# Order of the work at the seam between the first graph layer and the first attention block

### What is the reference?

```python
# stage 0, last layer; h is the layer's input, x the stage's input
h = leaky_relu((A_norm @ h @ W_gcn[1] + b_gcn[1]) @ W_mlp[1] + b_mlp[1], negative_slope=0.01)
x = x + h
xl = maximum(layernorm(x), 0.0)                    # input of stage 1
# stage 1, block i
y = layernorm(xl) * (1.0 + cond @ s1_w[i] + s1_b[i]) + (cond @ b1_w[i] + b1_b[i])
v = y @ wv[i] + bv[i]; q = y @ wq[i] + bq[i]; k = y @ wk[i] + bk[i]
attn = softmax(q k^T / sqrt(128) + log(edge count)), per head, over existing edges
```

### What was edited?

The first block gets an order of tiles of its own (`n1_first`). Scale and bias of row 0 are multiplied ahead of the last H tile, and `Sa`, `Ba`, `Ta` of row 0 and `Sa`, `Ba` of row 1 now belong to the first layer's tiles; VectorE conditions row 0 ahead of the last leaky step. Value tile 0 comes ahead of row 1's transposes, and each later value tile ahead of the next row's. Statistics of rows 2 and 3 move behind value tile 0 and row 1's low part. The split of the query weight is made in two stages on ScalarE and GpSimd, during the H tiles; the load of the key weight is issued ahead of row 0's high part. The four edge masks move from ahead of the bias split to behind row 3's low part and the query; the diffusion step weights move from behind value tile 0 to behind the last head's probabilities. One of the two mix groups ahead of the block goes inside it, three groups instead of two come ahead of the first query, and the one at head 1 is left out of the first block. Blocks 1 to 3 keep their order.

```diff
+def l1_order(last, first=False):
 
     ln = lambda s, t: [("S" + s, t), ("B" + s, t)]
     scores = lambda h: [("s", h, j) for j in range(NT)]
     PT = lambda h: [("PT", h, m) for m in range(NT)]
-    o = [("Ta", 1)] + ln("a", 2) + ln("a", 3) + [("v", 0), ("v", 1), ("Ta", 2), ("Ta", 3), ("v", 2)]
+    if first:
+        o = [("v", 0), ("Ta", 1)] + ln("a", 2) + [("v", 1), ("Ta", 2)] + ln("a", 3) + [("v", 2), ("Ta", 3)]
+    else:
+        o = [("Ta", 1)] + ln("a", 2) + ln("a", 3) + [("v", 0), ("v", 1), ("Ta", 2), ("Ta", 3), ("v", 2)]
     o += [("q", 0), ("k", 0), ("v", 3)] + scores(0) + [("q", 1), ("k", 1)]
     for h in range(1, HEADS):
...
-                   + [("H", 1, t) for t in range(4)])
+                   + [("H", 1, t) for t in range(3)] + [("Sa", 0), ("Ba", 0), ("H", 1, 3), ("Ta", 0), ("Sa", 1), ("Ba", 1)])
         n0 = Tiles(n0_names, pre.end)
         n0.banks = {n: (j + 4) % RING for n, j in n0.at.items()}
-        ahead = Tiles([("Sa", 0), ("Ba", 0), ("Sa", 1), ("Ba", 1), ("Ta", 0)], n0.end)
...
-            sp.wait_ge(tile_taken, n0.end)
-            sp.dma_start(rows(x_s), x[:]).then_inc(x_stored, 16)
 
...
+                    sp.wait_ge(tile_taken, n0.base + n0.at[("H", 1, NT - 1)] + 1)
+                    sp.dma_start(rows(x_s), x[:]).then_inc(x_stored, 16)
                 load_cond(nxt, 0, i * 2 + 2)
...
                 d = both[:, j, j * P:(j + 1) * P]
                 g.tensor_tensor(d, d, ident[:], ALU.add).then_inc(adj_step, 1)
             low_weight(W1, slot(W1))
-            for t in range(NT + 1):
-                if t < NT:
-                    root_and_mean(ENTRY_X[t], t)
-                if t:
-                    inverse_root(ENTRY_XL[t - 1], t - 1)
+            root_and_mean(ENTRY_X[0], 0)
+            root_and_mean(ENTRY_X[1], 1)
+            inverse_root(ENTRY_XL[0], 0)
+            low_part(W1 + 1, slot(W1 + 1), (0, 1))
+            root_and_mean(ENTRY_X[2], 2)
+            inverse_root(ENTRY_XL[1], 1)
+            root_and_mean(ENTRY_X[3], 3)
+            low_part(W1 + 1, slot(W1 + 1), (2,))
+            inverse_root(ENTRY_XL[2], 2)
+            low_part(W1 + 1, slot(W1 + 1), (3,))
+            inverse_root(ENTRY_XL[3], 3)
 
             def block_lows(i, last):
-                for j in (1, 2, 3, 4):
+                for j in (2, 3, 4) if i == 0 else (1, 2, 3, 4):
                     low_weight(i * 6 + (W1 + j), j % 3)
                 for t in range(NT):
...
             hw(4)
-            for t in range(NT):
+            def adjacent(t):
                 act.wait_ge(adj_step, 2 * t + 2)
                 a.activation(adj[:, t, :], both[:, t, :], ACT.Copy, accum_out=rowsum[:, 0, t:t + 1]).then_inc(row_sums, 1)
+
+            adjacent(0)
+            adjacent(1)
             leak(1, 0)
+            hw(W1 + 1)
             leak(1, 1)
             block_input(0)
+            adjacent(2)
             leak(1, 2)
+            adjacent(3)
             block_input(1)
             leak(1, 3)
+            lw(W1 + 2)
+            high(n0, n0.base, ("Ta", 0), yT_h[:, :, 0:P])
+            block_input(2)
...
-                norm_rows("a", 1)
                 if first:
+                    value(0)
+                    norm_rows("a", 1)
                     block_input(3)
-                lwi(2, b)
-                hwi(1)
-                value(0)
-                hwi(2)
-                value(1)
-                norm_rows("a", 2)
-                norm_rows("a", 3)
-                value(2)
+                    hwi(2)
+                    value(1)
+                    norm_rows("a", 2)
+                    value(2)
+                    norm_rows("a", 3)
+                else:
+                    norm_rows("a", 1)
+                    lwi(2, b)
+                    hwi(1)
+                    value(0)
+                    hwi(2)
+                    value(1)
+                    norm_rows("a", 2)
+                    norm_rows("a", 3)
+                    value(2)
                 query_key(0)
                 value(3)
                 lwi(3, after(("v", NT - 1)))
...
             dve.wait_ge(row_tops, NT)
             v.tensor_scalar(hasedge[:], rowsum[:, 1, :], 1.0, None, ALU.min)
-            for j in range(NT):
+
+            def edge_mask(j):
                 dve.wait_ge(cnt_act, j + 1)
                 v.scalar_tensor_tensor(mask[:, j, :], ln_c[:, j, :], 1.0 / SCALE, mask[:, j, :], ALU.mult, ALU.add)
...
             first_layer_out(2)
+            dve.wait_ge(ct_stored, 32)
+            conditioned(n0, n0.base, "a", 0, ENTRY_XL[0])
+            first_layer_out(3)
+            low(n0, n0.base, ("Ta", 0), HI_AHEAD, yT_l[:, :, 0:P], yT_h[:, :, 0:P])
             first_layer_stats(2)
-            first_layer_out(3)
-            dve.wait_ge(ct_stored, 32)
-            conditioned(ahead, ahead.base, "a", 0, ENTRY_XL[0])
             block_input_stats(1)
-            conditioned(ahead, ahead.base, "a", 1, ENTRY_XL[1])
-            low(ahead, ahead.base, ("Ta", 0), HI_AHEAD, yT_l[:, :, 0:P], yT_h[:, :, 0:P])
+            conditioned(n0, n0.base, "a", 1, ENTRY_XL[1])
             first_layer_stats(3)
-            block_input_stats(2)
 
             def attention_block(i, last, first=False):
...
-                transposed("a", 1)
-                if not first:
+                if first:
+                    value(0)
+                    transposed("a", 1)
+                    block_input_stats(2)
+                    conditioned(T, b, "a", 2, i * 8 + 10)
+                    block_input_stats(3)
+                    value(1)
+                    transposed("a", 2)
+                    conditioned(T, b, "a", 3, i * 8 + 11)
+                    value(2)
+                    transposed("a", 3)
+                    edge_mask(0)
+                    edge_mask(1)
+                else:
+                    transposed("a", 1)
                     split_biases(i)
-                conditioned(T, b, "a", 2, i * 8 + 10)
+                    conditioned(T, b, "a", 2, i * 8 + 10)
+                    conditioned(T, b, "a", 3, i * 8 + 11)
+                    value(0)
+                    value(1)
+                    transposed("a", 2)
+                    transposed("a", 3)
+                    value(2)
+
+                query(0)
                 if first:
-                    block_input_stats(3)
-                conditioned(T, b, "a", 3, i * 8 + 11)
-                value(0)
-                if first:
-                    step_weights()
-                value(1)
-                transposed("a", 2)
-                transposed("a", 3)
-                value(2)
-
-                query(0)
+                    edge_mask(2)
+                    edge_mask(3)
                 key(0)
                 if first:
                     split_cond(1, 1)
...
                 probs_T(HEADS - 1)
+                if first:
+                    step_weights()
                 mean_value(HEADS - 1)
...
 
+            pe.wait_ge(weight_lo, 4)
+            taken(n0, B, ("U", KT - 1))
+            for t in range(NT):
+                if t == NT - 1:
+                    pe.wait_ge(emb_step, 9)
+                    condition(n0, B, "a", 0, 1)
+                tile0(("H", 1, t), [bias_to_rows(3, bias_rows)] + products(hb_h[1], hb_l[1], t, wh[s], wl[s]))
+            transpose_rows(n0, B, "a", 0)
+            condition(n0, B, "a", 1, 1)
+            mix_group(EARLY_SETS, 0)
+
             def attention_block(i, last, mixed_ahead=0):
-                T = n1_last if last else n1
+                T = n1_last if last else n1 if i else n1_first
...
 
-                pe.wait_ge(tile_taken, b - 1)
-                transposes(bank_of(("Ta", 1)), [cols(yp, 1, k) for k in range(KT)]).then_inc(tile_ready, 1)
-                for t in range(2, NT):
-                    condition(T, b, "a", t, i * 2 + 1)
-                pe.wait_ge(tile_taken, b)
+                def first_rows():
+
+                    begin(T, b, ("Ta", 1))
+                    transposes(bank_of(("Ta", 1)), [cols(yp, 1, k) for k in range(KT)]).then_inc(tile_ready, 1)
+
                 w = weight(0)
-                value(0, w)
-                if not mixed_ahead:
+                if i == 0:
+                    taken(n0, n0.base, ("Ta", 0))
+                    value(0, w)
                     mix_in_block(1)
-                value(1, w)
-                transpose_rows(T, b, "a", 2)
-                if not mixed_ahead:
+                    taken(n0, n0.base, ("Ba", 1))
+                    first_rows()
+                    condition(T, b, "a", 2, 1)
+                    value(1, w)
+                    transpose_rows(T, b, "a", 2)
+                    condition(T, b, "a", 3, 1)
+                    value(2, w)
+                    transpose_rows(T, b, "a", 3)
                     mix_in_block(1)
-                transpose_rows(T, b, "a", 3)
-                value(2, w)
+                else:
+                    pe.wait_ge(tile_taken, b - 1)
```

(80 more changed lines are left out.)

### What does the profiler show before the change?

One profiled execution on the slowest core, in us unless ns is written; L12 is line 12 of the kernel. 1 busy time (PEld: TensorE's weight loads), 2 busy tenths in 40 slices (PEclk: granted clock), 3 DMA queues, 4 the chain that ended last, 5 costly groups with the idle time before them and its releaser, 6 DMA issues. The chain is left out here.

```text
span 871.2 us, 13200 instructions
## 1 busy us (share of the span) xinstructions
PE 833.7 (96%) x4222; PEld 633.8 (73%) x4223; DVE 559.8 (64%) x1221; ACT 397.5 (46%) x646; POOL 230.5 (26%) x253
## 2 busy tenths in 40 slices
PE   5999789999889999999999999999999999999998
PEld 3666457767577779777787787787786976688786
DVE  7999987748957675676668576764766665720210
ACT  4999893325345622355423364233663235431200
POOL 4000023208431025502226122334013424422200
PEclk9999999999999999999999999999999999999999
DMA  8989934715516653644634447436367368130100
GB/s 188 204 208 230 259 82 120 179 59 133 160 54 123 183 136 109 149 104 125 165 103 138 113 101 200 94 109 147 104 184 187 120 185 209 50 97 1 49 13 36
DMA packets 59349, 113.42 MB, mean 130 GB/s; under 512 B 4372, under 2 KB 4936, under 8 KB 59292
## 3 DMA queue, kind: packets, MB, share of 16 engines
q1 hardware_dynamic: 42108, 79.00, 38.4%
q10 hardware_dynamic: 17184, 33.69, 11.9%
HBM read 105.33 MB, written 7.34 MB: 129 GB/s over the span
## 5 line engine op out<-in xcount | busy, mean ns | idle before, releaser
L686 POOL TENSOR_TENSOR wl<-wraw,wh 128x512 fp32r<-128x512 f32 x140 | 180.2, 1321 | 386.6 <-ACT wh L764 353.2
L1802 PE MATMUL ring<-ohs,ohd 128*128 128x512 f32 x312 | 79.3, 406 | 6.6 <-DVE ohs L1313 6.5
L1802 PEld LDWEIGHTS ring<-ohs,ohd 128*128 128x128 f32 x312 | 58.8, 194 | 31.3 <-issue 18.7
L1291 DVE SCALAR_TENSOR_TENSOR ohd<-iota,dstT,vals 128x256 fp32r x156 | 69.6, 481 | 4.9 <-issue 3.4
L764 ACT ACTIVATE wh<-wraw 128x2048 fp32r<-128x2048 f32 x35 | 66.9, 1910 | 9.2 <-DMA wraw<-in_L_gnn_wk 4.8
L789 ACT ACTIVATE yT_h<-ring 128x512 fp32r<-128x512 f32 x32 | 19.0, 597 | 97.8 <-PE ring L1718 97.8
L813 ACT ACTIVATE ohs<-iota,minus_srcT 128x512 fp32r<-128x512 f32 x78 | 52.3, 713 | 13.3 <-PE ring L1802 7.0
L691 POOL TENSOR_TENSOR rstd<-ve,half 128x1 f32<-128x1 f32 x44 | 24.1, 550 | 105.8 <-DVE ve L1142 105.5
L1729 PE MATMUL mix_ps<-quad,att_shift 120*32 120x512 f32 x384 | 50.3, 603 | 1.5 <-DMA quad<-in_L_gnn_basis 1.5
L1700 PE MATMUL ring<-yT_l,wh 128*128 128x512 f32 x128 | 49.8, 389 | 0.0
L1700 PE MATMUL ring<-yT_h,wh 128*128 128x512 f32 x128 | 49.8, 389 | 0.0
(11 more groups left out here) (390 smaller groups left out, 2150.1 us busy)
## 6 DMA issues: line engine op xcount, KB each, us to landing
quad<-in_L_gnn_basis SPq DMA_DIRECT2D x60, 960.0 KB, 8.1
wraw<-in_L_gnn_m_w ACTq DMA_DIRECT2D x8, 1024.0 KB, 9.4
mix_scratch<-mixed SPq DMA_DIRECT2D x128, 32.0 KB
wraw<-in_L_gnn_wv ACTq DMA_DIRECT2D x4, 1024.0 KB, 5.2
wraw<-in_L_gnn_wq ACTq DMA_DIRECT2D x4, 1024.0 KB, 5.2
wraw<-in_L_gnn_wk ACTq DMA_DIRECT2D x4, 1024.0 KB, 5.4
wraw<-in_L_gnn_wo ACTq DMA_DIRECT2D x4, 1024.0 KB, 5.2
wraw<-mix_scratch ACTq DMA_DIRECT2D x4, 1024.0 KB, 5.6
```

What stands on the lines that cost most here:

```text
L686: last = g.tensor_tensor(wl[s][:, k, :], wraw[s][:, k, :], wh[s][:, k, :].bitcast(F32), ALU.subtract)
L1291: return v.scalar_tensor_tensor(out, at.unsqueeze(1).broadcast_to([P, 4, HALF]), dstT[:, e], vals[:, e, :].rearrange("p a b -> p (a b)").u ...
L1802: last = te.matmul(ring[:, banks[b], :], ohd[:, s, b, :], ohs[:, s, :], start=False, stop=False)
```

### What were the times without the change?

| what | value |
|---|---|
| time, median of 3 runs | 873.79 us (873.46 to 874.17) |
| span of the profiled execution | 871.2 us |
| TensorE (PE) busy | 833.7 us, 96% |
| VectorE (DVE) busy | 559.8 us, 64% |
| ScalarE (ACT) busy | 397.5 us, 46% |
| GpSimd (POOL) busy | 230.5 us, 26% |
| mean granted TensorE clock | 0.990 of full speed |

### What was expected?

The prediction took TensorE to bound the kernel, busy 96% of the span. From 873.8 us it took 3.9 at the first query and 0.4 at head 1, giving about 869.5 us, range 866.7 to 871.9.

### What happened to the run time?

About level: a run takes 0.33% less time than it did.

| | before | after |
|---|---|---|
| time, median of 20 runs | 874.62 us (872.62 to 878.59) | 872.47 us (866.45 to 875.36) |
| ratio to before, 95% interval | | 0.9967 (0.9955 to 0.9980) |
| span of the profiled execution | 871.2 us | 872.2 us |
| DVE busy / POOL busy | 559.8 / 230.5 us | 556.7 / 229.6 us |

What follows compares the result with a forecast made beforehand.

Steps and rivals of the forecast that it cites:

- TensorE is bound, the time is in its waits and its slow matmuls at the seam: Whole kernel: TensorE busy 96% of the span; at the seam it waits 4.1 us and 2.8 us, then matmuls run slowly.
- The first value starts 5 us earlier: First block's first value tile: start near 228 instead of 233.19, with conditioning and one mix group moved into the waits.
- Values 1 and 2 wait about 1 us each: First block's value tiles 1 and 2: each waits about 1 us for transposed low parts, behind statistics made inside the block.
- Most slow matmuls go with the 2.8 us: At the third value tile: early key weight fetch removes the 2.8 us wait and most matmuls of 0.63 instead of 0.39 us.
- The first query comes 3.9 us earlier: First block's first query: start at about 244.0 instead of 247.92, a gain of 3.9 us.
- 0.4 us more at head 1, where a mix group is left out: Head 1 of the first block: leaving out the mix group is worth 1 us at most, counted as 0.4 us.
- The way to end slower: At the seam: ScalarE before the query weight, key fetch colliding with x's store; two 3.2 us waits, about 876 us; slower 0.05.
- Masks and step weights fall into VectorE's idle time: First block: the moved masks and diffusion step weights fall where VectorE is idle; no size was given.

Runs made afterwards that it cites:

- the rows alone: The kernel after with the key weight's load and the query weight's split back at their old places behind row 3's block input; time 1.0031 of before (1.0013 to 1.0049).

### Why was the prediction right in the whole and wrong in its steps?

The change made the kernel 2.9 us faster (1.7 to 3.9); the prediction had 4.3 us off a kernel of 873.8 us. The kernel before took 873.79 us in the three runs that the prediction started from, and 874.62 in the set of runs that the result comes from. The measured ratio on the first gives 870.9 us, inside the range of 866.7 to 871.9; the median of the kernel after, 872.47, lies 0.6 us above it. The 1.6 us that the trace shows at the seam would have given 872.2, just outside. The direction and the place were foreseen; that the time came so near 869.5 is in part luck.

The main cause of the gain is the key weight, loaded early, with the query weight split early. In the kernel before, ScalarE stood before that load with value and transposed tiles queued behind it, and VectorE was held just as long (to 241.86 against 241.87 us) by three step-weight products that took 3.40 us beside GpSimd's split of the query weight; TensorE waited 2.8 us and then ran eight matmuls at 0.56 to 0.63 us instead of 0.39. With the weights alone moved, and GpSimd's split out of VectorE's way, the first output tile of the block came 3.51 us earlier and the time was 0.9965 of before (0.9945 to 0.9985), about the ratio of the whole change (0.9967). With everything but the weights the first query came 3.0 us later and the time was 1.0031 of before (1.0013 to 1.0049). The load and the split were always moved together.

- "TensorE is bound, the time is in its waits and its slow matmuls at the seam": right. Of the 1.6 us won at the seam nothing was lost on the way through the four blocks, up to 727 us.
- "The first value starts 5 us earlier": it started 4.7 us earlier. Right, but it was the wrong place to count. With the rows alone it started 6.2 us earlier and the kernel became slower: what stood behind it, the key weight at ScalarE, set the end.
- "Values 1 and 2 wait about 1 us each": 0.94 and 1.11 us. Right.
- "Most slow matmuls go with the 2.8 us": this step failed. Those behind value tile 2 went, and others came behind the wait for row 0, which was 2.5 us: value tile 0 took 0.9 us more to its last matmul than in the kernel before. With that wait filled by nine matmuls the first query came 1.52 us earlier, in the one execution profiled. The prediction took the new order's waits as idle time and left out what can follow them.
- GpSimd's split beside VectorE: this was not in the prediction at all. The early split began 0.11 us before VectorE's addition of row 2, which took 1.71 us instead of 0.69, ahead of row 0's conditioning. With the split moved behind the next root the addition took 0.69 us and row 0 came 1.02 us earlier. The clock stayed up in that execution too: the collision had stretched the wait from 1.5 to 2.5 us. In all four kernels with the split at the early place this addition took 1.71 to 1.80 us, in the four others 0.69.
- "The first query comes 3.9 us earlier": this is the term of the sum that was too large; it came 1.6 us earlier. What was missing is in the two items above: with the split moved, which removed both, it came 4.16 us earlier than before.
- "0.4 us more at head 1, where a mix group is left out": nothing. TensorE's wait for the key's low part there went from 0.16 to 1.20 us. With the group put back at head 1, the first query and head 1's scores started within 0.01 us of where they had.
- The way to end slower, ScalarE standing before the query weight and the key load colliding with the store of x: the trace shows neither. ScalarE split the query weight at 215.63 us without a wait, the H tiles ran on without one, and the key weight landed 5.0 us after its issue at 224.26, long before its split at 236.44.
- "Masks and step weights fall into VectorE's idle time": nothing in the trace speaks against it. The masks ran in two pairs of 1.28 us, and behind each VectorE waited for ScalarE anyway (2.64 and 0.77 us); the step weights took 1.39 us at 306.75. They were not tried alone. The prediction also named the step weights as holding VectorE in the kernel before: right, and as long as ScalarE was held.

The seam of the one profiled execution gives 1.6 us and the timed runs 2.9 (1.7 to 3.9). Part of the difference may be the low clock falling differently from one execution to the next: ahead of the seam that alone made 1.6 us between two executions. Against a simple sum of what the seam shows stands the kernel with the weights alone and GpSimd's split at the early place: its first output tile came 1.42 us earlier, and its time was that of before (1.0008, 0.9990 to 1.0026). It stays open.

On the collision, the Trainium skill, page "SBUF — State Buffer", section "Who interferes with whom", states that a VectorE instruction with two SBUF inputs contends with a GpSimd instruction that reads SBUF, and its section "SBUF: two separate sides" that whichever starts first holds the shared port for its whole length. The traces agree: x and hv are both in SBUF, the long additions took 1.71 and 1.80 us, the second ending 0.55 us after the GpSimd subtraction it met, and row 0's conditioning right behind the addition, with one of its two 128x512 inputs in PSUM, took 0.73 us beside GpSimd's next subtraction, against 0.74 without one in the kernel before.

### What carries over to other kernels?

When work is moved into the shadow of another engine, look at what the engines beside it do in those microseconds: here a split on GpSimd, for which nothing waited at that moment, cost the chain 1.0 us by stretching one addition on VectorE, and 1.5 us more in the slow matmuls that followed the longer wait. Count a gain at the last tile that the wait ahead of it holds back, not at the first that starts sooner. Where two engines hold a tile until the same moment, look for a change that frees both. And take a long wait of TensorE at its length plus the slow matmuls that can follow it: filling the one of 2.5 us, even with work that nobody needs, gained 1.52 us at the first query here, and shortening it by 1.0 us gained 2.55, one profiled execution of each.

### What did the runs show of the hardware?

A wait of 2.5 us on TensorE was followed by a stretch at the low level of the clock (matmuls 0.43 us apart instead of 0.23, 1.2 instead of 2.4 GHz) in both executions with that wait (the kernel after, and the one with a mix group put back at head 1), but not at the same instructions; waits of 1.5 and 1.1 us at the seam were followed by none. In the kernel before, waits of 2.25 and 1.87 us close together were followed by it as well. The length of the wait does not decide alone. At 182 us all eight profiled executions have the same wait of 1.87 to 1.88 us; in six of them at least seven matmuls of 0.63 us follow, in two none. In the diffusion stage waits of 2.18, 2.43 and 2.48 us were followed by slow matmuls and one of 2.41 us by none. These timelines show it, the kernel after and the one with the mix group put back at head 1 at 182 us, then the kernel with the weights alone and the split later at 726 us:

```profile
182.61 0.50 PE L1745 MATMUL ring<-An_h,hb_h 128*128 128x512 f32 x1 [1.88 <-DVE hb_l L1446]
...
184.37 0.63 PE L1745 MATMUL ring<-An_h,hb_h 128*128 128x512 f32 x1
```

```profile
183.20 0.50 PE L1745 MATMUL ring<-An_h,hb_h 128*128 128x512 f32 x1 [1.87 <-DVE hb_l L1446]
...
184.47 0.39 PE L1745 MATMUL ring<-An_h,hb_l 128*128 128x512 f32 x1
```

```profile
726.47 1.07 PE L1742 MATMUL mix_ps<-quad,att_shift 120*32 120x512 f32 x8 [2.41 <-DMA quad<-in_L_gnn_basis]
...
728.04 0.40 PE L2195 MATMUL ring<-cur_h,adj_r 128*128 128x512 f32 x1
```

The Trainium skill, page "TensorE: Matmul & The Clock Gate", section "What's actually happening", has the clock gated to half by default and released by activity. With nine matmuls whose result nobody reads in the wait, the granted clock of 222 to 252 us was 1.00 here instead of 0.94, which agrees.

Tiny instructions grew long beside GpSimd's split too. The three step-weight products on VectorE (128x4, one scalar each) took 0.95 to 1.32 us each in the kernel before, in the middle of GpSimd's 9.95 us of splitting, and 0.49 us for all three in the kernel with the weights alone, where no split ran beside them. The timelines, before first:

```profile
238.46 3.40 DVE L1445 TENSOR_SCALAR rdw<-rinv,dw 128x4 f32<-128x4 f32 x3
```

```profile
240.20 0.49 DVE L1458 TENSOR_SCALAR rdw<-rinv,dw 128x4 f32<-128x4 f32 x3
```
